# Mamba stage on eight cores: the first B row spread by TensorE, B rows loaded ahead of a weight matrix, and the rotation-table wait moved

### What is the reference?

```python
# Mamba: d = 512 channels, S = 16 states, 256 tokens
x_dbl = silu(conv(x @ W_in)) @ W_x
dt_in, Bm, Cm = x_dbl[..., :R], x_dbl[..., R:R + S], x_dbl[..., R + S:]
dt = softplus(dt_in @ W_dt + b_dt)
def step(h, ins):
    u_t, dt_t, B_t, C_t = ins
    dA = exp(dt_t[:, :, None] * A)
    h = dA * h + dt_t[:, :, None] * B_t[:, None, :] * u_t[:, :, None]
    return (h, einsum('bds,bs->bd', h, C_t))
# thought: four steps on one vector, the normalised last token
thought = x_norm[:, -1, :] @ agg_w + agg_b
for _ in range(4):
    t = gelu(layer_norm(thought) @ d1_w + d1_b)
    thought = thought + (t @ d2_w + d2_b)
out = x + sigmoid(x @ gate_w + gate_b) * (thought @ bc_w + bc_b)[:, None, :]
```

### What was edited?

The B row of state 0 no longer comes through DRAM: TensorE multiplies a broadcast column of the identity with `bc` into a free half of bank 2, which lies in the decay banks of state 1. ScalarE's decays of state 1 therefore wait until VectorE has read it. The pieces of B rows to load begin with row 1. `thought_up` is issued after the B and C rows, and ScalarE waits for it after the decays of state 2 (before: 0); its eight splitting pieces are made beside states 2 to 9 (before: 0 to 7). In the thought block the wait for the rotation tables moves from VectorE's first instruction to ScalarE ahead of the gate, a small pad tile moves the block's tiles in memory, and TensorE waits for the third weight parts before the first down product.

```diff
-PIECES = (0, 1, 4, 8, 12, 16)
+PIECES = (1, 4, 8, 12, 16)
...
+        first_b = psum[:, MC // 2, TOK:2 * TOK]
...
-        def drive_by(eng, n, part=slice(0, MC)):
+        def drive_by(eng, n, row, part=slice(0, MC)):
             shape = [P, part.stop - part.start, TOK]
-            return eng.tensor_tensor(drive[:, n % SLOTS, part, :], dtu[:, part, :], b_all[:, n, :].unsqueeze(1).broadcast_to(shape),
-                                     ALU.mult)
+            return eng.tensor_tensor(drive[:, n % SLOTS, part, :], dtu[:, part, :], row.unsqueeze(1).broadcast_to(shape), ALU.mult)
...
             sh.thought_small.load(sp, io)
-            sh.thought_up.load(sp, io)
             sp.wait_ge(bc_ready, 1)
...
                 sp.dma_start(c_far(j), bc_dram[MS + n, :].partition_broadcast(P)).then_inc(c_far_loaded, 16)
+            sh.thought_up.load(sp, io)
             sh.thought_down.load(sp, io)
...
             for m in range(MC):
+                if m == MC // 2:
+                    pe.wait_ge(const_made, 3)
+                    pe.wait_ge(bc_ready, 1)
+                    pe.matmul(first_b, sh.ident[0:2 * MS, 0:1].broadcast_to([2 * MS, P]), bc[:, :], start=True, stop=True).then_inc(b_mm, 1)
                 pe.matmul(psum[:, m, 0:TOK], w_dt[:, m * P:(m + 1) * P], dt_in[:, :], start=True, stop=True).then_inc(dt_mm, 1)
             pe.wait_ge(diag_made, MC)
-            pe.wait_ge(bc_ready, 1)
...
             for n in range(MS):
+                if n == 1:
+                    act.wait_ge(first_driven, 1)
...
-                if n == 0:
+                if n == 2:
                     sh.thought_up.wait(act)
                 if n == SUMS_FROM:
                     sh.thought_down.wait(act)
-                if n < 2 * PARTED:
-                    w, piece = piece_at(n)
+                if 2 <= n < 2 + 2 * PARTED:
+                    w, piece = piece_at(n - 2)
...
-            v.memset(psum[:, DECAY:DECAY + 4, 0:2 * TOK:TOK], 0.0).then_inc(resets_made, 1)
+            v.memset(psum[:, DECAY:DECAY + 2, 0:2 * TOK:TOK], 0.0).then_inc(resets_made, 1)
...
-                v.wait_ge(b_loaded[0], 16)
-                link.mark(drive_by(v, 0, part))
+                v.wait_ge(b_mm, 1)
+                link.mark(drive_by(v, 0, first_b, part))
             link.wait()
+            v.memset(psum[:, decay_bank(1):decay_bank(1) + 2, 0:2 * TOK:TOK], 0.0).then_inc(first_driven, 1)
+            v.wait_ge(first_driven, 1)
...
+        sb("f_apart", [P, 128])
...
+                if i == 0:
+                    sh.wait_thirds(pe)
                 pe.wait_ge(hid_ready, i + 1)
...
+            act.wait_ge(sh.rope.made, 8)
             act.wait_ge(gate_mm, NT)
...
-            v.wait_ge(sh.rope.made, 8)
             v.wait_ge(sh.kv_hi_made, 1)
```

More of the change, by code:

```diff
@@ L411, in stage_mamba @@
             "bc_mm", "dt_in_mm", "dt_in_ready", "bc_ready", "bc_stored"))
+        b_mm, first_driven = s("m_b_mm"), s("m_first_driven")
         dt_mm, dt_positive, abs_made, log_done, dt_ready, dtu_ready = (s("m_" + n) for n in (
@@ L529, in _ @@
                     pool.wait_ge(scan_done, n - SLOTS + 1)
-                drive_by(pool, n).then_inc(drive_ready, 1)
+                drive_by(pool, n, b_all[:, n, :]).then_inc(drive_ready, 1)
                 if n - 2 in FAR:
@@ L550, in split_late @@
             pool.wait_ge(ctx_lo_made, 1)
-        sh.split_late = split_late
+        sh.split_late, sh.wait_thirds = split_late, lambda eng: eng.wait_ge(third_made, 2 * PARTED)
         @block.tensor
```

### What did one profiled run look like?

How to read it: one execution, slowest core, us unless ns; L and a number is a source line. 1 busy time by engine, 2 the same in 40 slices (tenths; PEclk the granted TensorE clock), 3 DMA queues, 4 the chain that set the end, 5 groups by cost and what they waited for, 6 DMA issues and landing times.

```text
span 405.3 us, 6748 instructions; the slowest of 8 cores (399.1 to 405.3 us)
## 1 busy us (share of the span) xinstructions
PE 352.7 (87%) x2292; PEld 272.6 (67%) x2292; DVE 265.7 (66%) x675; ACT 267.9 (66%) x575; POOL 177.9 (44%) x158
## 2 busy tenths in 40 slices
PE   7948878889799748889998999879999799999993
PEld 6623222388678537777897887769787589977772
DVE  1679989978555647995687867745367784424212
ACT  3766975455154547757989889797537689984222
POOL 0059999919600035876549567662205431000000
PEclk9977989999855659999999999999999999999998
DMA  6498800008920015672645745633009850000000
GB/s 164 144 213 276 282 4 1 0 2 235 322 91 2 2 59 155 128 159 60 133 102 180 150 78 134 113 88 88 2 1 290 228 125 2 0 2 0 2 1 13
DMA packets 32679, 40.84 MB, mean 101 GB/s; under 512 B 20364, under 2 KB 22700, under 8 KB 31533
## 3 DMA queue, kind: packets, MB, share of 16 engines
q1 hardware_dynamic: 32645, 40.41, 38.7%
HBM read 38.09 MB, written 0.21 MB: 95 GB/s over the span
## 4 chain that ended last, share of the span: by engine, by line
PE 37%; ACT 11%; DVE 6%; issue 4%; DMA 2%; SPq 2%; POOL 1%; DVEq 0%; ACTq 0%; POOLq 0%
PE psum L1675 5%; PE psum L2248 4%; PE psum L2558 4%; PE psum L1757 3%; ACT L237 3%; PE psum L188 3%; PE psum L190 2%; PE psum L189 2%; PE psum L2576 2%; PE psum L1745 2%; PE psum L2238 2%; DVE s_acc L2011 2%; PE psum L2201 2%; PE psum L2255 1%; PE psum L244 1%
## 5 line engine op out<-in xcount | busy, mean ns | idle before, releaser
L237 ACT ACT_TABLE_LOAD x38 | 48.8, 1283 | 1.5 <-PEq L2768 0.8
L2011 DVE SCALAR_TENSOR_TENSOR s_acc<-psum,s_conv,s_acc 128x255 f32<-128x255 f32 (+2 forms) x96 | 38.8, 474 | 15.9 <-ACT s_acc L1828 15.9
L461 POOL TENSOR_TENSOR m_drive<-m_dtu,m_b_all 128x1024 f32<-128x1024 f32 x15 | 35.5, 2383 | 23.6 <-DVE m_dtu L742 23.6
L758 DVE TENSOR_TENSOR_SCAN m_state<-psum,m_drive 128x1024 f32<-128x1024 f32 x16 | 36.4, 2283 | 2.5 <-POOL m_drive L461 1.9
L608 PE MATMUL psum<-m_read,ident 128*128 128x512 f32 x52 | 27.9, 666 | 8.5 <-DVE m_read L770 8.4
L677 ACT ACTIVATE psum<-m_dt,m_a 128x255 f32<-128x255 f32 x64 | 26.7, 462 | 11.7 <-DVE m_state L758 8.5
L1757 PE MATMUL psum<-s_ring_out,s_yg 128*128 128x256 f32 x128 | 32.1, 396 | 1.3 <-DVE s_yg L2056 1.3
L1757 PEld LDWEIGHTS psum<-s_ring_out,s_yg 128*128 128x128 f32 x128 | 24.5, 198 | 4.8 <-ACT s_ring_out L1878 1.2
L1967 POOL TENSOR_TENSOR s_sq_sum<-s_sq_sum,s_sq 128x512 f32<-128x512 f32 x15 | 19.2, 1278 | 16.4 <-ACT s_sq L1884 16.3
L608 PEld LDWEIGHTS psum<-m_read,ident 128*128 128x128 f32 x52 | 9.9, 208 | 22.6 <-DVE m_read L770 13.5
L1936 POOL TENSOR_TENSOR s_d_eye<-s_d,s_eye_c 128x512 f32<-128x512 f32 x4 | 5.5, 1385 | 40.4 <-POOLq L2682 40.4
(11 more groups left out here) (385 smaller groups left out, 1044.3 us busy)
## 6 DMA issues: line engine op xcount, KB each, us to landing
s_ring_in<-in_s_w_in SPq DMA_DIRECT2D x32, 256.0 KB, 4.9
x_w_gu<-in_x_w_gu SPq DMA_DIRECT2D x1, 4224.0 KB
s_ring_out<-in_s_w_out SPq DMA_DIRECT2D x16, 256.0 KB, 5.2
x_w_dn<-in_x_w_dn SPq DMA_DIRECT2D x1, 2112.0 KB
f_d_w<-in_f_d_w SPq DMA_DIRECT2D x2, 1024.0 KB, 12.1
s_w_bc<-in_s_w_bc SPq DMA_DIRECT2D x1, 2048.0 KB, 10.4
a_w_q<-in_a_w_q SPq DMA_DIRECT2D x1, 2048.0 KB, 15.9
a_w_o<-in_a_w_o SPq DMA_DIRECT2D x1, 2048.0 KB, 21.9
```

The source lines that it names most:

```text
L237: act.add_instruction(mybir.InstLoadActFuncSet(name=self.nc.get_next_instruction_name(), act_func_set_id=TABLE_OF[function]))
L461: return eng.tensor_tensor(drive[:, n % SLOTS, part, :], dtu[:, part, :], b_all[:, n, :].unsqueeze(1).broadcast_to(shape), ALU.mult)
L758: v.tensor_tensor_scan(flat(state, n % SLOTS), decay, flat(drive, n % SLOTS), 0.0, ALU.mult, ALU.add).then_inc(scan_done, 1)
L2011: ins = v.scalar_tensor_tensor(out=dst[:, f, back:SEQ], in0=bank(b)[:, f, 0:SEQ - back], scalar=k.conv[:, row, SK - 1 - back:SK - back], i ...
```

### What were the times without the change?

| | before |
|---|---|
| time, median of 3 runs | 406.99 us (406.54 to 407.35) |
| time of the profiled execution | 407.06 us |
| its span, slowest core (8 cores: 399.1 to 405.3) | 405.3 us |
| TensorE busy | 352.7 us (87%) |
| ScalarE busy | 267.9 us (66%) |
| VectorE busy | 265.7 us (66%) |
| GpSimd busy | 177.9 us (44%) |
| 16 scans on VectorE: busy, mean of one | 36.4 us, 2283 ns |
| idle before the scans, of it for GpSimd's drives | 2.5 us, 1.9 us |
| decays on ScalarE, 64 parts: busy, mean of one | 26.7 us, 462 ns |
| drives on GpSimd, 15: busy, mean of one | 35.5 us, 2383 ns |

### What was predicted before the run?

VectorE's scans were taken to set the pace to Mamba's end, experts and thought block following in a chain. Scan 3 4.4 us later, less 1.2 from GpSimd and 1.2 in the thought block: 409.0 us, range 405.8 to 411.3.

### What happened to the run time?

The kernel now needs 0.53% more time.

| | before | changed |
|---|---|---|
| median | 407.10 us (8 runs) | 409.24 us (8 runs) |
| ratio, 95% interval | | 1.0053 (1.0032 to 1.0073) |
| profiled execution: time | 407.06 us | 410.84 us |
| its slowest core, span | core 0, 405.3 us | core 6, 409.1 us |
| its 8 cores, mean span | 402.7 us | 404.2 us |

The change made the kernel slower, by 2.1 us (1.3 to 3.0). A few executions ran in a slower state of the chip (415.89 us here): the medians count them, the ratios and their intervals leave them out. The page of the changed kernel names another releaser for most of the scans' idle time; columns: line, engine, operation, output<-inputs, count | busy, mean ns | idle before, releaser.

What follows compares the result with a forecast made beforehand.

Steps and rivals of the forecast that it cites:

- the sign: Whole kernel: slower by over 0.2%, chance 0.75; within 0.2%, 0.10; faster by over 0.2%, 0.15.
- the place of the loss: Mamba stage, scan 3: ScalarE waits for the first thought matrix ahead of the decays of state 3; 4.4 us later.
- The first B row: Start of the scans: the 2.11 us wait for the row goes; scan 0 can start near 24 instead of 25.98 us.
- The gain is swallowed at scan 3: Scan 3: landing, one splitting piece (0.63 us) and decays (1.67 us) set its start, whatever was gained before.
- The size of the loss at scan 3: Scan 3: matrix lands near 37.2 us, so the scan starts near 39.5 instead of 35.13 us, 4.4 us later.
- What GpSimd gives back: Mamba scans: GpSimd catches up while VectorE stands still, giving back about 1.2 of 1.9 us of waits for drives.
- The thought block: Start of the thought block: VectorE's first instruction can start at 106.45 instead of 107.71 us, 1.2 us gained.
- The sum: Whole kernel: Mamba ends 3.2 us later, less 1.2 us in the thought block, 2.0 us slower.
- The strongest other side: Matrix lands by 31 us, ScalarE's wait hides behind the scans, gains of 2.0 and 1.2 us stay: 403.8 us.

### Why was the prediction right?

The main cause of the measured +2.1 us: the load of the first thought matrix (1 MB) was moved behind the B and C rows, it landed 19.7 us after the store of those rows was issued, and ScalarE stood 4.3 to 8.5 us for it, depending on the core, ahead of the decays of state 3. VectorE's scan of state 3 then waited 5.0 to 5.7 us for those decays on seven of eight cores. With that one load put back ahead, all else as changed, the ratio of the time to that of the kernel before went from 1.0053 to 0.9949, which is 4.3 us.

The mechanism and the sign were right, and so was the place of the loss. Three terms of the sum were larger in the forecast than in the traces, and the total is nearer than they are. Point by point, with times after the store as means over the cores unless a core is named:

- **The first B row.** Foretold: scan 0 two microseconds earlier. Shown: 10.1 to 8.1 us after the store on a core that had waited 2.11 us for the row. But two of the eight cores had hardly waited for the row before (scan 0 at 8.0 us), so the mean gain was 1.5 us (9.61 to 8.13).
- **The gain is swallowed at scan 3.** Foretold: scan 3 is set by the landing, one piece and the decays, whatever was gained before. Shown: scan 3 came 2.22 us after ScalarE's first splitting piece of that matrix began, and with the first row brought through DRAM again it came 2.21 us after. The row is not without effect there, though: with it in the queue again the matrix, and so scan 3, came 1.7 us later, and the ratio was 1.0065 (1.0048 to 1.0082). The time alone doesn't tell this from parts that add up, as scan 0 came only 0.9 us later. In the trace before, the place in the queue foretold the late landing: the second matrix, behind the same rows, had landed 15.3 us after its issue. For one queue the Trainium skill, "DMA: Bandwidth & Descriptors", section "Queues, rings and completion order", says that each DMA engine consumes descriptors in ring order. The traces of the two kernels fit it: the two loads of 1 MB took 14 to 18 us to land behind the rows (11 and 15 on one core), and the first took about 9 us ahead of them.
- **The size of the loss at scan 3.** Foretold 4.4 us, from a landing estimated for core 0 at 37.2 us, 21.3 after the store. It was 19.7 after the store (19.9 on core 0), and scan 3 lost 3.2 us (18.77 to 21.95; 2.9 on core 0). This term was sized 1.2 us too large. The estimate took 1 us off for 128 KB less ahead, as transfer. On core 0 the queue also issued the load 1.9 us sooner after the store (5.09 against 6.99), and it took 14.8 us to land where the second matrix had taken 15.2.
- **What GpSimd gives back.** Foretold 1.2 us. From scan 3 to scan 15 the loss shrank from 3.2 to 2.1 us: 1.1 given back. The waits for drives did not vanish: scan 10 still waited 0.9 us for its drive on the slowest core, where the kernel before waited 1.2 for the same drive and 0.6 for that of scan 9.
- **The thought block.** Foretold: 1.2 us, as VectorE's first instruction needn't wait for the rotation tables. That step measured 1.15 us (1.83 to 0.68 from the sum to the instruction), but it was not kept whole: a product of two columns beside GpSimd's tables rose from 0.16 to 0.76 us, and ended about 0.02 us after the tables on all eight cores. With this part alone the first thought vector came 0.75 us sooner after the sum, and the kernel took 0.9986 of the time (0.9968 to 1.0004), which shows neither a gain nor none. The term left out what the freed engine would now run beside. For two SBUF inputs on VectorE against GpSimd the Trainium skill, "SBUF — State Buffer", section "Who interferes with whom", says that the two contend for a shared read interface when GpSimd's instruction reads SBUF too, and calls it an exclusive lock. The product that ended with GpSimd's tables fits.
- **The sum.** Foretold +3.2 at the end of the Mamba stage and +2.0 in all. The traces show +2.1 at the last scan and +1.0 at VectorE's first thought instruction; with 0.4 us more behind that instruction, the mean core takes 1.4 us longer from the store to its end (386.5 to 387.9). The measured +2.1 us (1.3 to 3.0) has 1.4 within its interval, but its middle lies nearer to the forecast than the terms do, and that part of the agreement is luck. The mean core span over the timed executions of the changed kernel (all but the one of 415.89 us) is 404.2 us, as in the profiled one, against 402.7 in the profiled execution before and 402.9 in ten later ones of that kernel; the remaining 0.6 us lies in how far the slowest core is behind the mean, which sets the time. In the profiled execution that was partly chance at the head: the slowest core issued its store at 20.07 us, the others at 14.7 to 16.6, after TensorE had waited 3.2 us for its first weights, which no part of the change touches. In the other six that core was not the slowest. What makes up the 0.6 us isn't shown.

The strongest other side, that the matrix lands by 31 us and both gains stay, would have asked for a landing 15 us after the store. One of eight cores came near it (first piece after 16.4 us) and its VectorE waited only 1.6 us ahead of scan 3.

ScalarE's place in line was the cause, and not the traffic of the late load. With its wait and pieces moved two states on, the ratio was 1.0079 (1.0060 to 1.0099), because GpSimd then stood 6.3 us for the same piece ahead of its drive of state 5. With all readers, GpSimd's too, moved behind the landing, the last scan started 55.0 us after the store instead of 59.7, with the load as late as before. VectorE's idle before all 16 scans was then 0.6 to 1.3 us, which bounds what the late traffic can cost them. That kernel still took 1.0024 of the time (1.0004 to 1.0044). Behind the scans, a compare on VectorE ended 2 us later on every core, with GpSimd's row of subtractions, and TensorE's output product took 5.1 to 6.7 us instead of 3.7 on six of eight cores, at a granted clock of 0.50 for part of it. What else the time went to isn't shown.

### What carries over to other kernels?

When a load is moved behind others in one queue, find a load of its size in that place in the trace, take its landing, and ask for every engine which instruction waits for it and what stands behind that in its program; moving one engine's wait only shows the next engine's. A gain ahead of such a wait reaches the end only as far as it brings the landing forward too, until the wait is gone. And when a wait is taken away, look at what runs beside the freed instructions: beside GpSimd, VectorE gave back a third of 1.15 us at once.

### What did the runs show of the hardware?

VectorE's integer compare (128x256) was held by GpSimd through more than one instruction. It took 2.46 us when it began behind two of four subtractions (in the kernel before and the changed one), 4.46 us when it began at the start of the four (each about 1.12 us; the kernel with all readers of the matrix moved behind its landing), and 2.66 us on the one core of that kernel where it began 1.8 us later. It ended 0.15 us after the last subtraction each time. Three compares of the same shape right behind it took 0.68 us together. The Trainium skill, "SBUF — State Buffer", section "Who interferes with whom", tells of a lock held for the whole instruction; here the wait lasted for the whole row of instructions, and the measurement decides.
